# A gated cross-attention and expert block: another order of the opening, and six expert chunks begun with their early tokens

### Which function is being tuned?

```python
x = x + tanh(g_xattn) * gamma * attention(layernorm(x), ctx, ctx)   # per batch of 64 rows x 256: 8 heads of 8 rows,
                                                                    # softmax over 256 positions
t = layernorm(x)                                  # 256 values per token
logits = t @ gate_w.T                             # 32 experts, the 8 largest kept, softmax over them
h = silu(t @ w_gate[e].T) * (t @ w_up[e].T) * weight[t, e]          # 96 inner rows for each expert
x = x + tanh(g_ffn) * sum_e h @ w_down[e].T
```

### What does the change do?

In the opening: the rows of all tiles are loaded ahead of `consts`; the context rows of tiles 1 to 3 come after the stacking of tile 0. Tile 0 is normalised and split first on VectorE, and the two DMAs of its high keys are issued by ScalarE instead of SyncE. Tiles 1 to 3 are normalised by ScalarE (scale and bias, the bias made on GpSimd). The first quarter of the values of tile 0 is loaded separately from the rest. `keep_awake` has 28, 8, 6 and 4 products behind four waits ahead of the scores, where it had 24 behind one; inside the loop 4 in place of 6, up to the second half of step 0.

At the turn from attention to experts: chunks 0 to 5 are computed as 12 units of 256 tokens, first the early tokens of all six, then the late ones. The hidden values get a place for 8 chunks (in the memory of `ks` and `qs`), the split weights 8 places in place of 6. The first downs come after the twelfth unit.

```diff
...
-WEIGHT_RING = 6
+WEIGHT_RING = 8
-H_RING = 4
+H_RING = 8
-EARLY = 3
+HALVES = 6
...
-AWAKE = (24, 6)
+AWAKE = (28, 8, 6, 4)
...
+        unit_ps = [bank[i][:].rearrange("p (m t) -> p m t", m=2) for i in range(HALVES)]
...
+        UNITS, PARTS = 2 * HALVES, HALVES + CHUNKS
+        def chunk_of(n):
+            return n % HALVES if n < UNITS else n - HALVES
+        def tokens_of(n):
+            return slice(0, TOKENS) if n >= UNITS else slice(n // HALVES * L, (n // HALVES + 1) * L)
...
+        def gate_ps(n):
+            return g_ps[chunk_of(n) % GU_RING] if n >= UNITS else unit_ps[n % HALVES][:, 0, :]
+        def up_ps(n):
+            return u_ps[chunk_of(n) % GU_RING] if n >= UNITS else unit_ps[n % HALVES][:, 1, :]
         ATTENDED, TURNED_TOKENS, ROUTED = 6, 8, 9
...
                 sp.dma_start(slot(ks, 1, t), rows(k_hi, t)).then_inc(k_stacked[t], 16)
+                stack_low_keys(t)
+            def stack_low_keys(t):
                 sp.wait_ge(k_lo_done, t + 1)
...
-            sp.dma_start(consts[:], eye_marks).then_inc(consts_in, 16)
             for t in range(1, TILES):
                 sp.dma_start(xin[:, t], by_row(x_rows[:, t])).then_inc(rows_in[t], 16)
+            sp.dma_start(consts[:], eye_marks).then_inc(consts_in, 16)
+            stack_queries(0)
+            stack_low_keys(0)
+            sp.dma_start(vals[:, 0, :, 0:JOBS], v_cols[:, 0, :, 0:JOBS]).then_inc(vals_in[0], 16)
+            for t in range(1, TILES):
                 sp.dma_start(knat[:, t], k_stack[t - 1, 0::SLOTS_D]).then_inc(k_in[t], 16)
-            stack_keys(0)
-            stack_queries(0)
-            sp.dma_start(vals[:, 0], v_cols[:, 0]).then_inc(vals_in[0], 16)
+            sp.dma_start(vals[:, 0, :, JOBS:], v_cols[:, 0, :, JOBS:]).then_inc(more_vals_in, 16)
             stack_keys(1)
...
+            def offsets():
+                pool.tensor_scalar(minus[:, 1:], mv[:, 1:, 0], -1.0, None, ALU.mult).then_inc(minus_done, 1)
+                pool.wait_ge(minus_done, 1)
+                pool.wait_ge(rstd_done, 2)
+                pool.tensor_tensor(shift[:, 1:], minus[:, 1:], rstd[:, 1:], ALU.mult).then_inc(shift_done, 1)
             def low_keys(t):
...
             ones(0)
+            ones(1)
             pool.memset(f32(mt2[:]), 0.0).then_inc(mt_zero, 1)
...
             deviation(1, TILES)
+            offsets()
             for t in range(1, TILES):
-                ones(t)
-                zeros(t)
+                if t >= 2:
+                    ones(t)
+                    zeros(t)
                 low_keys(t)
...
+            def normalise(t):
+                act.wait_ge(shift_done, 1)
+                if t >= 2:
+                    act.wait_ge(q_lo_done, t - 1)
+                act.activation(xn[:, t % 2, :], xin[:, t, :], ACT.Identity, scale=rstd[:, t:t + 1],
+                               bias=shift[:, t:t + 1]).then_inc(xn_done, 1)
             def high_queries(t):
...
-            def silu(c):
-                act.wait_ge(g_ready, c + 1)
-                if c >= 2:
-                    act.wait_ge(su_done, c - 1)
-                act.activation(sl[:, c % 2, :], g_ps[c % GU_RING], ACT.Silu).then_inc(sl_done, 1)
...
             act.activation(warm[:], half[:], ACT.Exp)
-            for t in range(TILES):
+            high_queries(0)
+            high_keys(0)
+            act.wait_ge(k_hi_done, 1)
+            act.wait_ge(ks_ones, 1)
+            for n in range(2):
+                act.dma_start(f32(ks[n::SLOTS_D, 0:GROUPS, :]), f32(k_hi[:, 0, :])).then_inc(k_stacked[0], 16)
+            for t in range(1, TILES):
+                normalise(t)
                 high_keys(t)
...
             results(STEPS - 1)
+            for n in range(4):
+                silu(n)
             high_tokens(TILES - 1)
             routing_exps(1)
-            silu(0)
-            for c in range(CHUNKS):
-                if c + 1 < CHUNKS:
-                    silu(c + 1)
-                high_hidden(c)
-                if c - 2 + WEIGHT_RING in range(WEIGHT_RING, CHUNKS):
-                    if c - 2 == 0:
+            silu(4)
+            silu(5)
+            for n in range(PARTS):
+                if n + 1 < PARTS and n + 1 >= 6:
+                    silu(n + 1)
+                high_hidden(n)
+                if n - 2 in range(WEIGHT_RING, CHUNKS):
+                    if n - 2 == WEIGHT_RING:
                         act.wait_ge(w_hi_done, WEIGHT_RING)
-                    weights_hi(c - 2 + WEIGHT_RING)
+                    weights_hi(n - 2)
...
-            def hidden(c):
-                dve.wait_ge(sl_done, c + 1)
-                dve.wait_ge(u_ready, c + 1)
-                if c >= 1:
-                    dve.wait_ge(hf_done, c)
-                dve.tensor_tensor(su[:], sl[:, c % 2, :], u_ps[c % GU_RING], ALU.mult).then_inc(su_done, 1)
-                if c >= 1:
-                    low_hidden(c - 1)
-                dve.wait_ge(su_done, c + 1)
-                if c == 0:
-                    dve.wait_ge(wb_done, 2)
...
+            def gated(n):
+                dve.wait_ge(sl_done, n + 1)
+                dve.wait_ge(u_ready, n + 1)
+                if ring_free(n) > 0:
+                    dve.wait_ge(hf_done, ring_free(n))
+                dve.tensor_tensor(su[:, place_of(n)], sl[:, place_of(n)], up_ps(n), ALU.mult).then_inc(su_done, 1)
+            def weighted(n):
+                dve.wait_ge(su_done, n + 1)
+                if n in (0, HALVES):
+                    dve.wait_ge(wb_done, 1 if n == 0 else 2)
+                if ring_free(n) > 0:
+                    dve.wait_ge(hl_done, ring_free(n))
+                dve.tensor_tensor(hf[:, place_of(n)], su[:, place_of(n)], wb[:, tokens_of(n)], ALU.mult).then_inc(hf_done, 1)
+            for t in range(2):
+                dve.memset(f32(qs[:, t * GROUPS:(t + 1) * GROUPS, :]), 0.0).then_inc(qs_zero, 1)
             moments(0)
+            normalise_first()
+            first_low_queries()
             first_low_keys()
-            moments(1)
-            normalise(0)
-            first_low_queries()
-            moments(2)
-            moments(3)
-            normalise(1)
+            for t in range(1, TILES):
+                moments(t)
             for it in range(FIRST, STEPS - 2):
...
                         maxima(it + 2, j)
-                    if j == 1 and it < 0:
-                        normalise(it + 4)
                     if j == 1 and pair_at(it) is not None:
...
             shares(0)
-            routed(0)
             inverse(PAIRS - 1)
             divided(PAIRS - 1)
+            routed(0)
             residual(TILES - 1)
+            gated(0)
+            gated(1)
             normalise_tokens(TILES - 1)
+            gated(2)
+            gated(3)
             low_tokens(TILES - 1)
+            weighted(0)
+            weighted(1)
             logits(1)
...
             routed(1)
-            for c in range(CHUNKS):
-                hidden(c)
-            low_hidden(CHUNKS - 1)
+            low_hidden(0)
+            for n in range(2, PARTS):
+                if n >= 4:
+                    gated(n)
+                low_hidden(n - 1)
+                weighted(n)
+            low_hidden(PARTS - 1)
             for n in range(TILES // 2):
...
                     pe.wait_ge(vals_in[t], 16)
+                if s == 1:
+                    pe.wait_ge(more_vals_in, 16)
                 if s >= 1:
...
-            early, late = slice(0, TOKENS // 2), slice(TOKENS // 2, TOKENS)
-            def start_gate(c):
+            def unit_gate(n):
+                c, tokens = chunk_of(n), tokens_of(n)
+                if n < HALVES:
+                    pe.wait_ge(w_lo_done, c + 1)
+                else:
+                    pe.wait_ge(su_done, n - HALVES + 1)
+                gate_or_up(gate_ps(n), GATE, c, tokens)
+            def unit_up(n):
+                gate_or_up(up_ps(n), UP, chunk_of(n), tokens_of(n)).then_inc(u_ready, 1)
+            def unit(n):
+                unit_gate(n)
+                unit_up(n)
+            def whole_chunk(c):
+                n = c + HALVES
                 pe.wait_ge(w_lo_done, c + 1)
-                gate_or_up(g_ps[c], GATE, c, early)
-            def start_up(c):
-                gate_or_up(u_ps[c], UP, c, early)
-            def finish_chunk(c):
-                gate_or_up(g_ps[c], GATE, c, late).then_inc(g_ready, 1)
-                gate_or_up(u_ps[c], UP, c, late).then_inc(u_ready, 1)
-            def whole_chunk(c):
-                pe.wait_ge(w_lo_done, c + 1)
-                pe.wait_ge(sl_done, c - GU_RING + 1)
-                gate_or_up(g_ps[c % GU_RING], GATE, c, slice(0, TOKENS)).then_inc(g_ready, 1)
-                pe.wait_ge(su_done, c - GU_RING + 1)
-                gate_or_up(u_ps[c % GU_RING], UP, c, slice(0, TOKENS)).then_inc(u_ready, 1)
+                if n < UNITS + GU_RING:
+                    pe.wait_ge(su_done, UNITS - HALVES + 2 * (c % GU_RING) + 1)
+                else:
```

(152 more changed lines are left out.)

### Where does the old version spend its time?

How to read it: one execution, slowest core, us unless ns; L and a number is a source line. 1 busy time by engine, 2 the same in 40 slices (tenths; PEclk the granted TensorE clock), 3 DMA queues, 4 the chain that set the end, 5 groups by cost and what they waited for, 6 DMA issues and landing times.

```text
span 195.8 us, 3492 instructions; the slowest of 8 cores (189.2 to 195.8 us)
## 1 busy us (share of the span) xinstructions
PE 173.4 (89%) x1288; PEld 139.6 (71%) x1288; DVE 114.8 (59%) x220; ACT 93.3 (48%) x180; POOL 69.2 (35%) x66
## 2 busy tenths in 40 slices
PE   7349989597988989995999999999999999999990
PEld 7338765254555556674988888888888888888890
DVE  3479577968988886644597335543334554333551
ACT  3211377478788787701455543354553345452210
POOL 5189303930860900001005543334554333551000
PEclk9955558879999999999799999999999999999999
DMA  3776999960031020000001322333220000000003
GB/s 67 215 216 173 286 351 338 359 187 9 3 113 48 5 80 3 2 0 3 0 2 35 130 80 80 99 111 114 80 80 3 0 0 0 0 3 2 0 2 109
DMA packets 9666, 16.59 MB, mean 85 GB/s; under 512 B 1328, under 2 KB 6064, under 8 KB 9648
## 3 DMA queue, kind: packets, MB, share of 16 engines
q1 hardware_dynamic: 9648, 16.36, 27.1%
HBM read 12.68 MB, written 0.52 MB: 67 GB/s over the span
## 4 chain that ended last, share of the span: by engine, by line
PE 74%; DVE 13%; DMA 4%; issue 3%; SPq 2%; ACT 2%; POOL 0%; ACTq 0%
PE bank L789 35%; PE bank L820 17%; PE bank L743 7%; DVE mt L491 6%; PE bank L687 6%; PE bank L674 3%; DMA knat<-in_qk_stack 3%; PE bank L720 2%; DVE on L503 1%; DMA qs<-q_lo 1%; PE bank L699 1%; PE bank L772 1%; DVE rec L496 1%; PE bank L751 1%; DVE y L667 1%
## 5 line engine op out<-in xcount | busy, mean ns | idle before, releaser
L337 POOL TENSOR_TENSOR w_lo<-ws,w_hi 128x768 fp32r<-128x768 f32 x24 | 44.8, 1866 | 54.4 <-ACT w_hi L409 53.9
L491 DVE TENSOR_REDUCE mt<-bank 128x2 fp32r<-128x512 f32 x64 | 40.9, 682 | 9.3 <-PE bank L687 9.0
L602 DVE TENSOR_TENSOR su<-sl,bank 128x512 f32<-128x512 f32 x24 | 16.5, 688 | 45.3 <-PE bank L789 44.9
L789 PE MATMUL bank<-xh,w_hi 128*128 128x512 f32 (+1 forms) x108 | 41.5, 384 | 0.0
L789 PE MATMUL bank<-xh,w_lo 128*128 128x512 f32 (+1 forms) x108 | 40.8, 378 | 0.0
L789 PE MATMUL bank<-xl,w_hi 128*128 128x512 f32 (+1 forms) x108 | 40.7, 377 | 0.0
L388 ACT ACTIVATE pr<-bank 128x512 f32<-128x512 f32 x64 | 34.9, 598 | 10.5 <-PE bank L699 9.6
L409 ACT CAST w_hi<-ws 128x768 fp32r<-128x768 f32 x18 | 15.0, 833 | 30.0 <-PE bank L820 30.0
L687 PE MATMUL bank<-ks,qs 32*128 32x256 f32 x128 | 20.9, 384 | 8.1 <-DMA qs<-q_lo 5.9
L820 PE MATMUL bank<-w_hi,hh 128*128 128x256 f32 x96 | 27.2, 283 | 0.0
L820 PE MATMUL bank<-w_hi,hl 128*128 128x256 f32 x96 | 27.1, 283 | 0.0
(11 more groups left out here) (81 smaller groups left out, 214.1 us busy)
## 6 DMA issues: line engine op xcount, KB each, us to landing
ws<-in_w_all SPq DMA_DIRECT2D x24, 384.0 KB, 3.3
vals<-in_v_cols SPq DMA_DIRECT2D x4, 512.0 KB, 6.0
ks<-k_hi SPq DMA_DIRECT2D x8, 128.0 KB, 3.7
qs<-q_hi SPq DMA_DIRECT2D x8, 128.0 KB, 2.9
xin<-in_x_rows SPq DMA_DIRECT2D x4, 128.0 KB, 4.1
ks<-k_lo SPq DMA_DIRECT2D x4, 128.0 KB, 3.6
qs<-q_lo SPq DMA_DIRECT2D x4, 128.0 KB, 3.4
out_rows<-y SPq DMA_DIRECT2D x4, 128.0 KB, 2.1
```

The lines of the kernel that those rows point to most:

```text
L337: pool.tensor_tensor(w_lo[:, c % WEIGHT_RING, :], ws[:, c % STAGE_RING, :], f32(w_hi[:, c % WEIGHT_RING, :]), ALU.subtract).then_inc(w_lo_ ...
L491: dve.tensor_reduce(mt2[:, s % SCORE_RING, :, row], s_ps[(JOBS * s + j) % BANKS], AX_X, ALU.max, negate=True).then_inc(max_done, 1)
L602: dve.tensor_tensor(su[:], sl[:, c % 2, :], u_ps[c % GU_RING], ALU.mult).then_inc(su_done, 1)
L789: last = pe.matmul(ps[:, tokens], w[:, r, col], x[:, k, tokens], start=(k == 0 and w is w_hi and x is xh), stop=(k == KT - 1 and w is w_lo))
```

### What were the times without the change?

| what | before |
|---|---|
| device time, median of 3 runs | 198.76 us (196.53 to 199.08) |
| the profiled execution: its own time | 197.59 us |
| its span (slowest core, core 0) | 195.8 us |
| spans of the other cores | 189.2 to 193.4 us |
| mean granted TensorE clock, core 0 / the others | 0.928 / 0.917 to 0.953 |
| busy: TensorE / VectorE / ScalarE / GpSimd | 89% / 59% / 48% / 35% of the span |
| first scores on TensorE, and the sums of step 0 | 12.64 us, 28.54 us |
| first 24 matmuls of `keep_awake` | 1.24 to 6.73 us, 5.49 us |
| row maxima on VectorE (L491) | 64, mean 682 ns, four for a step |

### Did it help?

The edit saved 4.2% of the run time.

The changed kernel takes 190.97 us (median of 4 runs, 189.56 to 193.41) against 198.71 us before (median of 4): a ratio of 0.9581, 95% interval 0.9485 to 0.9677, 7.7 us less. The profiled execution took 190.13 us; its slowest core spans 187.3 us (before 195.8), the others 183.0 to 187.2 (189.2 to 193.4).

The account below looks back on a forecast made before the run. The prediction took the opening and the turn to the experts both to lie on the path. Its terms, 0.8 + 4.5 + 3.4 = 8.7 us, led from 198.76 to 190.0 us, range 186.0 to 194.8.

Parts of the forecast that it names:

- The start: Ahead of tile 0's first scores: 46 fillers at 229 ns set the start, ending near 11.8 us, 0.8 us earlier.
- The step that failed: First scores to step 0's sums: no idle wait; if the clock stays up, 15.9 us shrink to 11.4, 4.5 less.
- The turn: Attention to experts: units fill 3.6 us idle, clock kept gives 1.3; less 1.5 for first down's wait, 3.4 us gained.
- The strongest way to the other side: Opening and turn: clock falls, fillers delay scores 3 us, exponentials late, half units hold up downs; 202 us; slower: 0.04.

### Why was the prediction right in its sum and wrong in its terms?

The forecast was 190.0 us; 190.97 were measured, 7.7 us less than before. The main cause: TensorE's clock no longer falls at the turn from attention to experts, and the opening brings the first sums earlier and keeps two engines from colliding on the slowest core.

The new turn alone brought 3.05 us (196.06 against 199.11 us, ratio 0.9847); 2.25 of its 2.8 us on the median core are the clock. The new opening is the larger part, but its size is not settled: alone it brought 3.8 us by the medians (195.31 against 199.11 us, its four runs from 191.13 to 196.79), and 5.1 us lie between the kernel with the new turn alone and the changed one. It is made of earlier sums (3.4 us on the median core with the opening alone) and, on the slowest core, the collision that no longer happens (3.2 us when it alone was removed from the kernel before), less what a new wait and a longer stretch at the lower clock take back.

On core 0, the slowest in both profiles, the span fell by 8.5 us, from 195.8 to 187.3: the first scores come 1.5 us earlier, the stretch from there to the first sums is 2.4 us shorter, the attention steps 1.8 us, and the turn with the experts 2.8 us. The forecast had 0.8, 4.5, nothing and 3.4 us for these.

- The start. The 46 products of zeros ahead of the first scores (fillers) were to set it, at 229 ns each, near 11.8 us. On core 0 the first 42 ran on without a gap and took 7.17 us (171 ns each), and a DMA set the start at 11.13 us: 1.5 us earlier, not 0.8. The new fillers without the new order of loads and normalisation left the first sums where they were (27.2 us) and the time too (ratio 1.0030), so the fillers alone do not make it; the new order without the new fillers was not run.
- The step that failed: no wait was to leave TensorE idle ahead of the scores, and "if the clock then stays up", the stretch from first scores to first sums was to shrink from 15.9 to 11.4 us, 4.5 us less. TensorE idled for 0.9 to 1.9 us ahead of the first scores, the clock fell at 11 to 17 us depending on the core, and the stretch took 13.5 us on core 0, 2.4 less. With 14 more fillers in that idle gap the clock stayed up to 18 us and beyond, and the median first sums came at 21.3 instead of 23.7 us; on the five cores where it stayed up through the whole stretch, this took 9.8 to 10.1 us. So the term was not too large for a clock that stays up; its condition failed.
- A term that the sum lacked. In the kernel before, GpSimd's first weight split ran beside VectorE's two small router operations on some cores, and one of them took 0.73 to 1.78 us instead of 0.23 or 0.15. With the old opening and GpSimd's first weight splits in their old place this happened on 10 of 32 cores (four kernels, one profile each); on seven of them TensorE then waited 1.2 to 1.8 us for the row maxima and its clock fell between 36 and 44 us, and in each of the four kernels the slowest core is such a one. Moving these splits to later steps in the kernel before, and nothing else, gave 3.2 us (194.89 against 198.08 us, ratio 0.9855, 0.9806 to 0.9903). With the new opening and the splits in their old place it happened on none of 32 cores: the router operations come 3.0 us earlier than before in the changed kernel and the first split 2.0 us later (medians of the cores), so they no longer meet. The opening's worth is thus not simply its 3.4 us of earlier sums.
- A second term that it lacked, of the other sign. An earlier start makes TensorE wait for tile 0's normalisation, which stands behind three weight chunks on GpSimd. In the changed kernel that cost 0.9 and 1.9 us on two cores; with the opening alone up to 3.1 us and a fall of the clock on three cores. In addition the lower clock lasts until 24 to 33 us in the changed kernel although the sums start earlier, so more of the steps fall into it: 53.3 us instead of 51.7. The two cores whose clock was back by 26.0 us took 51.4 and 51.7 us, the five where it came back at 31 to 33 us 53.3 to 53.9.
- The turn: 3.4 us forecast, 2.8 measured (106.7 to 103.9 us from the last sums to the last down on the median core). The forecast gave 1.3 us to the clock and most of the rest to idle time filled with useful half units (chunks on 256 of the 512 tokens). Zeros multiplied in the two gaps of the kernel before, no useful work moved, gave 2.25 us. By the difference the useful units are worth about 0.55 us net, since the first downs wait for VectorE's half units: TensorE is idle for 1.5 us of 90 to 100 us, 1.3 of them ahead of the first downs. That wait was foreseen, at 1.5 us.

The strongest way to the other side, that the clock falls all the same, the fillers then delay the scores by 3 us and the half units hold up the downs, for 202 us, came true in its first part only: the scores came 1.5 us earlier. So the sum came right in part by luck: an unforeseen gain on the slowest core and a start better than forecast made up for a clock that did not stay up.

At the turn the clock was 0.57 in 92 to 96 us after waits of 1.69 and 0.92 us, and 1.00 with the waits filled. The Trainium skill, "TensorE: Matmul & The Clock Gate", section "HAM oscillation — how this bites in real kernels", tells that waits of TensorE between groups of matmuls bring its clock down, so that the next group starts at the lower rate. The traces agree in this; the waits of the page's example are longer, DMA waits of about 3 to 5 us.

### What carries over to other kernels?

Before filling an idle gap with cleverly moved work, fill it with dummy products: that tells in one run how much of the gain is the clock. When a start is made earlier, look for what does not come earlier with it (here a weight load that an engine waits for, in program order, ahead of work on the path), since part of the gain goes there. With a time set by the slowest of several cores, compare cores inside one trace: what only the slowest core shows may be worth more than the stretch that all of them share.

### What did the hardware show unexpectedly?

- An operation of VectorE that reads two SBUF operands took 1.72 us instead of 0.23 while GpSimd split a weight chunk. The Trainium skill, "GPSIMD Engine Reference", section "Specifications", tells that GpSimd shares its SBUF interfaces with VectorE and contends with instructions of two SBUF inputs; the trace agrees, and shows a factor of 7. In the changed kernel VectorE's product with the routing weights (`hf`, two SBUF operands), 0.69 us before, takes 2.34 to 2.35 us in 13 of its 18 whole chunks on core 0, each time with a weight split beside it; these are off the chain, which stays on TensorE from 98 us to the last down.
- TensorE's rows show it busy for all of 15 to 25 us at a granted clock of 0.50, in both kernels: being busy in the rows did not bring the clock back. What does bring it back was not tried.
